# A four-layer graph network on one core: first layer's row loop over two buffers, b2 added there, live rows normalized group by group

### What does this kernel compute?

```python
h = relu(layernorm(x)); x = x + gcn(h, W1, b1, W2, b2)      # two GCN convolutions, 32 -> 16 -> 32
h = relu(layernorm(x)); x = x + propagate(h, steps=10)      # 0.9 * D^-1/2 A D^-1/2 f + 0.1 * h
h = relu(layernorm(x)); x = x + spline_conv(h, edge_attr)   # 4x4 tent basis
h = relu(layernorm(x)); x = x + attention(h, edges)         # 4 heads, each node to 16 fixed neighbours in the reference
# gcn_conv: deg = in-degree + 1; out = segment_sum(h[src] @ W * dinv[src] * dinv[dst], dst) + dinv^2 * h @ W + b
```

### What does the change do?

Seven things are done together. The row loop is split into `rows_start` (norm, signal to TensorE, b2 added to the rows in place) and `rows_finish` (the use of the product), with two row tiles and two halves of PSUM, so that chunk i is started before chunk i-1 is finished. The addition of b2 leaves the local loop (L1943) and the full-width operations (L1962). The sums of the second convolution are added before they are scaled, once. The live rows' norm and their segment sum form one pass over the groups, with a root of its own in each. The dense portions become 11 and 17 steps: the 4 in the middle join the first 7. POOL signals `own_landed` between two gathers, and DVE keeps the own rows on that. `own_rows_kept` is signalled behind the groups of the first `step`.

```diff
-DENSE = (7, 4, 17)
+DENSE = (11, 17)
...
-            sp.wait_ge(S["x2_spread"], 1)
-            dense_open(1)
-            dense_part(1)
             sp.wait_ge(S["sums_added"], 3)
             sp.dma_start(cpay[:, :, :], t_slast.rearrange("(p t) c -> p t c", t=COLS)).then_inc(S["sums_loaded"], 16)
             sp.wait_ge(S["pair_ready"], 1)
             sp.wait_ge(S["rows_stored"], 16 * 4)
-            dense_open(2)
-            dense_part(2)
+            dense_open(1)
+            dense_part(1)
...
-            gather_level(t_own, idx_cd, lambda t: XS[:, t, :], groups, 0)
+            gather_level(t_own, idx_cd, lambda t: XS[:, t, :], groups, 0, landed(live_chunk, 0, 5))
+            pool.sem_inc(S["own_landed"], 1)
...
+            def rows_start(side, c):
+                at = slice(c * CHUNK, (c + 1) * CHUNK)
+                k = rows_at[side, c]
+                rows = row_tiles[(k - 1) % 2]
+                X = (XD if side == "d" else XS)[:, at, 0:F]
...
+                norm(P, X, CHUNK, ln0["rows"] + k, rows, sq=rows)
+                signal("h_ready")
+                TT(X, X, bt(b2r[:, :], CHUNK), ALU.add)
+
+            def rows_finish(side, c):
...
+                y = y16[(k - 1) % 2]
+                if side == "d":
+                    v.wait_ge(S["y_ready"], y0["rows"] + k)
+                    TT(Z16[:, at, :], y, bc(inv[:, GCN_D, at], HID), ALU.mult)
+                    D()
+                    return
...
-            for side, c in rows_order:
-                (d1 if side == "d" else s1)(c)
+            for i, (side, c) in enumerate(rows_order):
+                rows_start(side, c)
+                if i > 0:
+                    rows_finish(*rows_order[i - 1])
+            rows_finish(*rows_order[-1])
...
-                TT(gS[:, :, :], gS[:, :, :], bt(b2r[:, :], CHUNK), ALU.add)
...
-            TT(B[:, :, :], B[:, :, :], bc(inv[:, GCN_D, :], F), ALU.mult)
-            TT(tmp, bc(pos[:, :], F), bt(carry64[:, 0:F], COLS), ALU.mult)
-            TT(XD[:, :, 0:F], XD[:, :, 0:F], bt(b2r[:, :], COLS), ALU.add)
+            TT(tmp, bc(seg["d", "head"][:, :], F), bt(carry64[:, 0:F], COLS), ALU.mult)
             D()
             TT(B[:, :, :], B[:, :, :], tmp, ALU.add)
             D()
-            TT(XD[:, :, 0:F], XD[:, :, 0:F], B[:, :, :], ALU.add)
-            D()
             v.wait_ge(S["sums_loaded"], 16)
+            TT(G[:, :, :], G[:, :, :], B[:, :, :], ALU.add)
+            D()
             TT(G[:, :, :], G[:, :, :], bc(inv[:, GCN_D, :], F), ALU.mult)
             D()
             TT(XD[:, :, 0:F], XD[:, :, 0:F], G[:, :, :], ALU.add)
...
-            nest(v, groups, 0, centred)
-            signal("root_ready")
-            v.wait_ge(S["root_done"], 2)
-            v.reciprocal(cvar, cstd)
-            D()
-            TT(cvar, cvar, out_c[:, :], ALU.mult)
-            D()
-            live_sums(None, cvar)
+                signal("root_ready")
+                v.wait_ge(S["root_done"], c + 2)
+                v.reciprocal(cvar[:, a0:a1], cstd[:, a0:a1])
+                D()
+                TT(cvar[:, a0:a1], cvar[:, a0:a1], out_c[:, a0:a1], ALU.mult)
+                D()
+
+            live_sums(centred, cvar)
...
+            v.wait_ge(S["own_landed"], 1)
             keep(groups, 0, live_chunk)
-            signal("own_rows_kept")
...
-            step(groups, 0, (live_chunk, 6), G, G, "prop_ready")
+            step(groups, 0, (live_chunk, 6), G, G, "prop_ready", "own_rows_kept")
...
-            signal("x2_spread")
             v.memset(prod[96:P, :], 1.0)
-            D()
-            dense(1)
...
-            dense(2)
+            dense(1)
```

More of the change, by code:

```diff
@@ L272, in gnn_kernel @@
         last_rows = cpay
+        row_halves = (hc, staged[:, 3, :])
         outer_t = (hT[:, 0:512], staged[:, 3, 0:512])
-        in_spare, in_gathered = (t[:, 0:XBUFS * DN * F].rearrange("p (i t f) -> p i t f", t=DN, f=F) for t in (spare, G[:, COLS // 2:, :].rearrange("p t f -> p (t f)")))
+        in_spare = spare[:, 0:XBUFS * DN * F].rearrange("p (i t f) -> p i t f", t=DN, f=F)
         in_rows = v_flat[:, F:F + XBUFS * DN * F].rearrange("p (i t f) -> p i t f", t=DN, f=F)
-        dense_x = [(in_spare if k < dense0[1] else in_gathered if k < dense0[2] else in_rows)[:, k % XBUFS, :, :] for k in range(DSTEPS)]
+        dense_x = [(in_spare if k < dense0[1] else in_rows)[:, k % XBUFS, :, :] for k in range(DSTEPS)]
         later_half = g_flat[:, COLS // 2 * F:]
@@ L298, in gnn_kernel @@
                  "dense_centred dense_squared dense_turned dense_h_kept dense_y dense_var dense_std dense_y_ready dense_y_turned dense_y_kept "
-                 "dense_y2 dense_centred2 dense_squared2 dense_var2 dense_std2 dense_ready dense_stored out_rows_ready pay_ready reloaded list_kept add_ready sums_added sums_loaded x2_spread local_ready local_stored "
+                 "dense_y2 dense_centred2 dense_squared2 dense_var2 dense_std2 dense_ready dense_stored out_rows_ready pay_ready reloaded list_kept add_ready sums_added sums_loaded own_landed local_ready local_stored "
                  "fin_ready fin_stored live2_counted rows2_ready own2_ready own2_rows_kept out1_ready rounds_open live_cleared live_counted own_rows_kept prop_ready consts_ready live_out_ready "
@@ L666, in _, with live_roots @@
                 norm(P, c + (ln0["h1d"] + 1), CHUNK)
-            act.wait_ge(S["root_ready"], 2)
-            nc.scalar.activation(cstd, cvar, ACT.Sqrt, bias=eps[:, :], scale=1.0 / F).then_inc(S["root_done"], 1)
+            groups = act.value_load(groups_i[0:1, 0:1], min_val=1, max_val=len(LEVELS[0]))
+            def live_roots(c):
+                a0, a1 = columns_of(LEVELS[0], c)
+                act.wait_ge(S["root_ready"], c + 2)
+                nc.scalar.activation(cstd[:, a0:a1], cvar[:, a0:a1], ACT.Sqrt, bias=eps[:, :], scale=1.0 / F).then_inc(S["root_done"], 1)
+            nest(act, groups, 0, live_roots)
             tied_high(0, 0)
@@ L812, in tied_settled, with turn, lin @@
                 pe.wait_ge(S["tied_kept"], ties * TIE_GROUPS + (0 if ties in (TIED_TIES, TIES) else TIE_STARTS))
-            def turn(n, groups, gw, k):
+            def turn(n, groups, gw, k, rows=hc):
                 pe.wait_ge(S["h_ready"], k)
                 for g in range(groups):
-                    i = nc.tensor.transpose(psT[0:gw, g * P:g * P + n], hc[0:n, g * gw:(g + 1) * gw], ident[0:n, 0:n])
+                    i = nc.tensor.transpose(psT[0:gw, g * P:g * P + n], rows[0:n, g * gw:(g + 1) * gw], ident[0:n, 0:n])
                 i.then_inc(S["ht_ps"], 1)
                 pe.wait_ge(S["ht_sb"], k)
-            def lin(n, cols, kind, k):
+            def lin(n, cols, kind, k, half=0):
                 if kind == "w1":
-                    turn(n, cols // GROUP, GROUP * F, k)
+                    turn(n, cols // GROUP, GROUP * F, k, row_halves[half])
                     for g in range(cols // GROUP):
-                        i = nc.tensor.matmul(psY[0:n, g * GROUP * HID:(g + 1) * GROUP * HID], hT[:, g * P:g * P + n], w1bd[:, :], start=True, stop=True)
+                        o = half * 512
+                        i = nc.tensor.matmul(psY[0:n, o + g * GROUP * HID:o + (g + 1) * GROUP * HID], hT[:, g * P:g * P + n], w1bd[:, :], start=True, stop=True)
                 elif kind == "w2":
@@ L906, in _ @@
             for k in range(len(rows_order)):
-                lin(P, CHUNK, "w1", lin0["rows"] + k + 1)
+                lin(P, CHUNK, "w1", lin0["rows"] + k + 1, k % 2)
             def live_counts(k, fwd):
@@ L955, in _ @@
             carry_row(k, seg["d", "bwd"], XD[:, 0, 0:F], F)
+            carry_row(k + 1, seg["d", "bwd"], XD[:, 0, INFO + 3:ROW], 1)
             dense(1)
-            carry_row(k + 1, seg["d", "bwd"], XD[:, 0, INFO + 3:ROW], 1)
-            dense(2)
             key_matrices(k + 1)
@@ L1032, in _, with gather_level @@
             groups = pool.value_load(groups_i[0:1, 0:1], min_val=1, max_val=len(LEVELS[0]))
-            def gather_level(table, i, cols, of, level):
+            def gather_level(table, i, cols, of, level, after=None):
                 chunks = (live_chunk, second_chunk)[level]
@@ L1039, in group @@
                         pool.indirect_dma_start(cols(t), None, table, offs(t, i)).then_inc(chunks[c], 16)
-                nest(pool, of, level, group)
+                nest(pool, of, level, group, after=after)
             def landed(chunks, level, times):
@@ L1261, in at_last, with norm @@
                 D()
-            def norm(n, X, cols, k, o, scale=None):
+            def norm(n, X, cols, k, o, scale=None, sq=sq):
                 v.tensor_reduce(mean[0:n, 0:cols], X, AX.X, ALU.add)
@@ L1293, in _ @@
             hc16 = hc[:, 0:CHUNK * HID].rearrange("p (t f) -> p t f", f=HID)
-            y16 = psY[:, 0:CHUNK * HID].rearrange("p (t f) -> p t f", f=HID)
+            y16 = [psY[:, i * 512:i * 512 + CHUNK * HID].rearrange("p (t f) -> p t f", f=HID) for i in range(2)]
```

(66 more changed lines are left out.)

### What does the profiler show before the change?

One profiled execution on the slowest core, in us unless ns is written; L12 is line 12 of the kernel. 1 busy time (PEld: TensorE's weight loads), 2 busy tenths in 40 slices (PEclk: granted clock), 3 DMA queues, 4 the chain that ended last, 5 costly groups with the idle time before them and its releaser, 6 DMA issues.

```text
span 3255.7 us, 21060 instructions
## 1 busy us (share of the span) xinstructions
PE 964.8 (30%) x4011; PEld 634.2 (19%) x4011; DVE 1999.2 (61%) x4056; ACT 324.9 (10%) x587; POOL 2206.8 (68%) x2032
## 2 busy tenths in 40 slices
PE   8936333031100008521000456624410131223200
PEld 2215222021100004210000345523410131111100
DVE  9957655737897725652745768858864342377710
ACT  4002100000000004210000122211100000000000
POOL 7777773176524577664667667777787777777776
PEclk9965555555555558765555555557765555556555
DMA  7652210011012031101112122220003000000000
GB/s 239 197 203 63 41 14 6 1 41 25 24 54 46 18 138 35 22 14 20 18 19 84 41 73 77 75 74 13 12 10 88 12 13 13 11 11 11 11 11 10
DMA packets 157527, 153.61 MB, mean 47 GB/s; under 512 B 101241, under 2 KB 142403, under 8 KB 155830
## 3 DMA queue, kind: packets, MB, share of 16 engines
q1 hardware_dynamic: 92790, 121.36, 11.1%
q0 software_dynamic: 64576, 30.76, 6.3%
HBM read 59.60 MB, written 93.37 MB: 47 GB/s over the span
## 4 chain that ended last, share of the span: by engine, by line
POOL 44%; issue 24%; DVE 16%; PE 6%; DMA 4%; DVEq 3%; ACT 1%; POOLq 1%; SPq 0%; ACTq 0%
POOL arena L1004 13%; POOL arena L1039 8%; POOL t_pair L1143 6%; POOL out_dram L1139 6%; POOL out_dram L1162 6%; POOL live_rows L1021 2%; POOL t_first_sums L1058 2%; DVEq L1174 2%; POOL t_hidden_sums L1058 2%; PE products L825 1%; DMA arena<-in_x_dram 1%; DVE arena L1386 1%; DVE arena L1385 1%; PE turned L817 1%; PE wide L874 1%
## 5 line engine op out<-in xcount | busy, mean ns | idle before, releaser
L817 PE MATMUL turned<-identity,staged 128*128 128x128 f32 (+1 forms) x301 | 76.9, 429 | 663.1 <-DVEq L1177 663.1
L1143 POOL DMA_INDIRECT t_pair<-arena,place_i x196 | 209.6, 1070 | 84.8 <-issue 62.2
L1139 POOL DMA_INDIRECT out_dram<-arena,out_dst_i x196 | 217.6, 1110 | 68.4 <-issue 61.2
L1004 POOL DMA_INDIRECT arena<-t_x,dst_rows_early x196 | 223.5, 1140 | 59.7 <-issue 59.7
L1162 POOL DMA_INDIRECT out_dram<-arena,index_i x196 | 199.7, 1019 | 64.0 <-issue 62.1
L1004 POOL DMA_INDIRECT arena<-node_rows,src_i x196 | 200.6, 1023 | 61.6 <-issue 59.4
L1004 POOL DMA_INDIRECT arena<-t_x,src_i x196 | 198.8, 1014 | 59.7 <-issue 59.7
L1004 POOL DMA_INDIRECT dst_rows_early<-in_x_dram,place_i x196 | 195.4, 997 | 60.4 <-issue 59.4
L817 PEld LDWEIGHTS turned<-identity,staged 128*128 128x128 f32 (+1 forms) x301 | 57.1, 219 | 679.2 <-DVEq L1177 679.2
L731 PE MATMUL wide<-arena 128*128 128x392 bf16 x784 | 172.4, 337 | 6.0 <-DVE arena L1386 6.0
L1039 POOL DMA_INDIRECT arena<-t_own,dst_rows_early x110 | 119.3, 1085 | 72.5 <-issue 53.1
(11 more groups left out here) (595 smaller groups left out, 3805.1 us busy)
## 6 DMA issues: line engine op xcount, KB each, us to landing
node_rows<-arena SPq DMA_DIRECT2D x2, 7056.0 KB, 29.0
arena<-in_x_dram SPq DMA_DIRECT2D x28, 448.0 KB, 3.5
out_dram<-arena SPq DMA_DIRECT2D x28, 448.0 KB, 2.5
t_x<-arena SPq DMA_DIRECT2D x4, 3136.0 KB, 23.7
t_own<-arena SPq DMA_DIRECT2D x2, 3528.0 KB, 11.3
staged<-in_x_dram SPq DMA_DIRECT2D x14, 448.0 KB
t_second<-arena SPq DMA_DIRECT2D x2, 3136.0 KB
staged<-in_x_dram SPq DMA_DIRECT2D x14, 441.0 KB
```

Source lines behind the costliest of these rows:

```text
L817: i = nc.tensor.transpose(psT[0:gw, g * P:g * P + n], hc[0:n, g * gw:(g + 1) * gw], ident[0:n, 0:n])
L1004: pool.indirect_dma_start(cols(t), None, table, offs(t, i)).then_inc(chunk_sem[c], 16)
L1139: pool.indirect_dma_start(out, offs(t, idx_outd), B[:, t, :], None, bounds_check=N - 1, oob_is_err=False).then_inc(scat, 16)
L1143: pool.indirect_dma_start(t_pair, offs(t, idx_pos), XD[:, t, :], None, bounds_check=SLOTS - 1, oob_is_err=False).then_inc(S["pair_scattere ...
```

### What were the times without the change?

| what | value |
|---|---|
| median of three runs | 3266.98 us |
| profiled execution, its own time | 3257.5 us |
| its span | 3255.7 us |
| busy: PE, DVE, ACT, POOL | 964.8, 1999.2, 324.9, 2206.8 us |
| chain that ended last, by engine | POOL 44%, issue 24%, DVE 16%, PE 6% |
| source rows gathered by POOL (L1004, `arena<-node_rows`) | issued from 261.7 to 520.8 us |
| row loop on DVE | 368.89 us to about 589.5 us |
| L1943, b2 added in the local loop, one of seven | 1.09 us |
| full-width DVE operations L1960 to L1971 | 942.08 us to 989.05 us |
| last rows of `t_x` landed for the live rows | 1072.9 us |
| first `step`, its groups on DVE (L2067 to L2080) | 1334.82 us to 1353.90 us |
| second gather of `t_own` on POOL, first to last issue | 1334.6 to 1388.4 us |
| scatter into `t_source_last` on POOL | 1746.0 us to 1859.3 us |
| the dense portion before `pair_ready` on DVE | 1805.41 us to about 1871.7 us |

### What was predicted before the run?

Up to the pair scatter DVE and POOL were taken to alternate on the chain, with only POOL's work behind it; 13 + 7 + 14 + 13 - 19 + 10 = 38 us gained, predicting 3229 us, range 3212 to 3247.

### Faster or slower?

Run time went down by 1.2%.

| | before | changed |
|---|---|---|
| median of four runs | 3264.95 us | 3222.03 us |
| all four | 3268.8, 3262.93, 3266.98, 3262.14 | 3232.28, 3221.8, 3221.6, 3222.27 |
| ratio, 95% interval | | 0.9879 (0.9866 to 0.9892) |
| profiled execution, its span | 3257.5 us, 3255.7 us | 3232.28 us, 3230.5 us |
| busy: PE, DVE, ACT, POOL | 964.8, 1999.2, 324.9, 2206.8 us | 958.9, 1986.1, 326.6, 2257.0 us |

The kernel is about 40 us faster by this ratio; a second set of runs of the same two kernels, told with the last experiment, gave 0.9907, some 30 us. What differs between the two is told with the last experiment.

What follows compares the result with a forecast made beforehand.

Steps and rivals of the forecast that it cites:

- The 86 us of waits for TensorE go: Row loop: nearly all 86 us of waits go, some 15 us of b2 additions come in; from 221 to about 149 us.
- 13 us net remain: Row loop: four more dense steps, 14.6 to 14.9 us each, start it 58 us later, behind POOL's gather; net 13 us earlier.
- the feared slowing of the steps: Strongest way to slower: dense steps slow beside the gather, POOL's instructions stretch, 19 us stay; 3275 us; slower by over 0.2%: 0.03.
- Seven b2 additions and two full-width operations less, 21 us: Local loop loses seven additions, 7 us; seven full-width operations of 6.7 us become five, 14 us.
- Live rows in one pass, 13 us: Live rows: sums end about 8 us behind the last landing instead of 21, a gain of 13 us.
- The later signal for the second gather of own rows loses 19 us: Second gather of own rows: its signal moves behind the groups of the step, a loss of 19 us.
- The earlier signal that the own rows have landed: `own_landed`, for the second gather of own rows: buys nothing, because DVE is busy with ties until 1331 us.
- At the end 10 us are gained: Before the pair scatter: DVE starts at about 1866 instead of 1875.9 us, behind the scatter into `t_source_last`; 10 us, not 66.
- All behind it only shifts: Behind the pair scatter: all work is POOL's and only shifts.

Runs made afterwards that it cites:

- the last experiment: The changed kernel, unchanged, run again and profiled a second time: median 3220.04 us, ratio 0.9907 to the kernel before.

### Why was the prediction right, with two of its terms too small?

Forecast were 3229 us (3212 to 3247) and a gain of 38 us; measured were 3222 us and a ratio of 0.9879, 40 us (0.9907, some 30 us, in a second set of runs). The main cause is that TensorE's products are no longer waited for in the first layer's row loop: with the chunks finished one by one again and all else kept, the kernel took 3282.5 us, 1.0074 of the kernel before, so that without this part the rest of the change would have been a loss. Two executions of the changed kernel were profiled. In the first, POOL's first gather (rows of x by destination) ended at 296 us, 36 us later than before; figures of a trace below are from the second, where it ended as before, if nothing else is said.

- **The 86 us of waits for TensorE go, 15 us of b2 come in, and the loop falls to 149 us.** It took 150.1 us, without one wait for a product. Finished one by one it waits 65.9 us, and takes 215.5. It had taken 219.9 us before and not 221: it ended at 588.8 us, where the forecast had read about 589.5.
- **Alone the loop would run into POOL's gather of source rows; four more dense steps start it 58 us later, behind the gather, and 13 us net remain.** It began 59.3 us later, 14.8 us for each step, so the feared slowing of the steps beside the gather did not come; the gather beside them issued its last column 7 us later (527.7 against 520.8 us), and nothing waited for it. The scatter of the live list behind the loop began 11.0 us earlier: 2 us less than forecast. The start was 1.3 us later and the loop 1.1 us longer than forecast, and the loop before had ended 0.7 us earlier than read. With the four steps back at their old place the loop waited 28.3 us for POOL and still ended at 547.2 instead of 578.3 us; that kernel took 3203.9 us, 14.7 less. The prediction had both ends of this at hand and did not say that the move itself is a loss.
- **Seven b2 additions and two full-width operations less, 21 us.** 20.7 us in the trace: 3.1 up to the scatter of the second convolution's sums, 17.6 between that and the next gather. These were not undone in an experiment of their own, but in all six traces of kernels that have them the two stretches took 203.3 to 204.1 and 150.4 to 150.8 us, against 206.9 and 168.4 before.
- **Live rows in one pass, 13 us.** 14.2 us between the two traces. With two passes again POOL idles 14.4 us more ahead of the next scatter, and the kernel took 3236.1 us.
- **The later signal for the second gather of own rows loses 19 us.** 21.6 us in the trace; with the signal back the kernel took 3198.9 us, 21.5 less. The groups of the step were priced right, 19 us, but the signal comes behind them: in the trace the last operation of the groups ends at 1307.3 us and POOL starts at 1310.27. The 3 us lie where DVE leaves the nested branches around the groups. No run isolates them, but they stood in the trace of before: behind the same groups DVE was idle for 3.66 us, until 1357.55 us. The earlier signal that the own rows have landed bought nothing, as forecast. It made POOL wait 3.1 us between two gathers instead of 0.3, and that cost nothing, since POOL then stood idle for DVE 37 us.
- **At the end 10 us are gained, not the 66 of the dense steps, since POOL's scatter sets the time.** The mechanism was right, the term was too small: 16.2 us. The scatter itself took 109.4 us instead of 113.3 (114.3 with the four steps put back beside it), and DVE went on 4.4 us behind its end, where nearly 7 had been counted for landing and reload: 3.9 and 2.3 us missing. Before, DVE went on 16.7 us behind the scatter: for 12.5 us it was still in the last dense step, and for 4.2 it waited for the reload, to which SP came only after the stores of the dense steps.
- **All behind it only shifts.** The pair scatter began 43.1 us earlier and the span ended 43.0 us earlier. In the first of the two profiled executions the work behind the pair scatter took 8 us longer than before, in the second as long as before.

The sum forecast was 13 + 21 + 13 - 19 + 10 = 38 us; the trace without the late gather has 11.0 + 20.7 + 14.2 - 21.6 + 2.6 + 16.2 = 43.1 us, and the timed ratio gives 40. The 2.6 us in the propagation rounds were not forecast, and are not shown to be the change's: in the other trace of the changed kernel this stretch took 411.5 us, as before, and with one or another part put back 408.2 to 412.9.

### What carries over to other kernels?

When a loop that waits for another engine is pipelined, look at once for what feeds it: here POOL's gather, which had nearly 50 us of slack before, would have become the next limit, with 28 us of waits. The four dense steps put ahead of the loop filled that wait, but they took 59 us: the list scatter behind the loop began 28 us later for them, and their absence gave only 16 us at their old place. A signal moved behind other work for the sake of a shared semaphore is priced by the gather that it releases, not by the work that it now follows: one such move took back 22 us. And of the work that leaves the end of a chain, only what lies behind the last other arrival counts; here 16 us, where the dense steps had taken 66. A reload that stood behind unrelated stores in one engine's program had been part of it, with 4.2 us.

### What did the runs show of the hardware?

- POOL's issue of a column of 128 rows took one of two times beside the same DVE loop, from about 24 us until that loop ended near 180 us: 1.02 us in the kernel before and in the second profile, 1.40 us in the first profile. Of the seven traces four have the shorter time and three the longer. Between 60 and 180 us that is 91 instructions against 71, while DVE did 546 against 563: DVE did 3% more where POOL did less. The gather ended 36.4 us later, and the loop behind it began 5.2 us earlier. What decides between the two was not found. These are the windows of 60 to 180 us, first profile of the changed kernel, then the kernel before (us, then busy us and count for each engine, PE clock, DMA share, GB/s):

```profile
60.00:180.00 120.00, 119.67 (x563) 32.15 (x562) 120.00 (x563) 4.69 (x5) 98.48 (x71) 1.00 0.58 189
```

```profile
60.00:180.00 120.00, 119.63 (x546) 31.27 (x546) 120.00 (x546) 5.18 (x6) 92.49 (x91) 1.00 0.60 195
```

- A POOL scatter instruction lasted about as long as the full-width DVE operation beside it, in the kernel before:

```profile
1109.24 6.69 DVE L2005 TENSOR_TENSOR arena<-arena 128x6272 f32<-128x6272 f32 x1
1110.36 6.45 POOL L1058 DMA_INDIRECT t_first_sums<-arena,dst_rows_early  x1 [0.30 <-issue]
...
1141.68 0.98 POOL L1058 DMA_INDIRECT t_first_sums<-arena,dst_rows_early  x1 [0.30 <-issue]
```

  6.45 us against 0.98 us without one. The first four of this scatter, each beside one such operation, took 6.44 to 6.87 us; the fifth, beside two operations (6.68 and 3.43 us), took 9.46. The Trainium skill, page "SBUF — State Buffer", section "Who interferes with whom", says that a DVE instruction with two SBUF inputs contends with a GpSimd instruction that reads SBUF, that the ports they share work as an exclusive lock, and that the order of issue decides which of the two is held up. The trace agrees: each of these POOL instructions began about 1 us after a DVE operation with two SBUF inputs (1110.36 against 1109.24 us) and ended behind it.
